# Banded attention: turned score products split into two 64-key halves

## What was changed

Each turned product of A1 had 128 key columns as weights and 64 queries moving. It becomes two products of 64 key columns each, with the same 64 queries moving, one into the output partitions 0 to 63 and one into 64 to 127. The turned products of A1 go from 512 to 1024. Their weights then have the shape of those of the plain products (32 rows, 64 columns); nothing else is changed.

```diff
@@ scores_turned
                             else:
                                 for w in range(2):
                                     lo = (2 * qt + w) * WIN
-                                    ins = pe.matmul(o[:, w * WIN:(w + 1) * WIN], k16[par][sl, g, lo:lo + P],
-                                                    q16[sl, par, g, lo:lo + WIN], start=False, stop=True,
-                                                    skip_group_check=True)
+                                    for half in range(2):
+                                        at = half * WIN
+                                        ins = pe.matmul(o[at:at + WIN, w * WIN:(w + 1) * WIN],
+                                                        k16[par][sl, g, lo + at:lo + at + WIN],
+                                                        q16[sl, par, g, lo:lo + WIN], start=False, stop=True,
+                                                        skip_group_check=True)
                         ins.then_inc(s["st"], 1)
```

## The program it belongs to

```python
def _L1_attn_ref(x, Wqkv, bqkv, Wout, bout):
    H = 16
    WIN = 64
    B, S, D = x.shape
    d = D // H
    pads = WIN // 2
    C = WIN
    N = S // C
    L = C + WIN - 1
    qkv = (x @ Wqkv.T + bqkv).reshape(B, S, 3, H, d).transpose(2, 0, 3, 1, 4)
    q, k, v = (qkv[0], qkv[1], qkv[2])
    kp = jnp.pad(k, ((0, 0), (0, 0), (pads, pads), (0, 0)))
    vp = jnp.pad(v, ((0, 0), (0, 0), (pads, pads), (0, 0)))
    ...
    scores = jnp.einsum('bhncd,bhnld->bhncl', qc, kb) / np.sqrt(d).astype(np.float32)
    band = (j >= c) & (j < c + WIN)
    scores = jnp.where(band, scores, -jnp.inf)
    attn = jax.nn.softmax(scores, axis=-1)
    o = jnp.einsum('bhncl,bhnld->bhncd', attn, vb).reshape(B, H, S, d)
```

## Baseline

| | before |
|---|---|
| median of 3 runs | 835.67 us (835.39 to 836.44) |
| profiled execution, its own time | 830.35 us |
| its span | 828.5 us |
| mean granted TensorE clock | 0.96 |
| TensorE busy (matmuls) | 758.8 us, 92% |
| VectorE, ScalarE, GpSimd busy | 520.7, 397.1, 405.2 us |
| share of TensorE in the chain that ended last | 69% |

### Profiler output for the unedited kernel

One profiled execution on the slowest core, in us unless ns is written; L12 is line 12 of the kernel. 1 busy time (PEld: TensorE's weight loads), 2 busy tenths in 40 slices (PEclk: granted clock), 3 DMA queues, 4 the chain that ended last, 5 costly groups with the idle time before them and its releaser, 6 DMA issues.

```text
span 828.5 us, 21710 instructions
## 1 busy us (share of the span) xinstructions
PE 758.8 (92%) x8278; PEld 580.5 (70%) x8288; DVE 520.7 (63%) x1496; ACT 397.1 (48%) x738; POOL 405.2 (49%) x379
## 2 busy tenths in 40 slices
PE   4998988999999998989998899589999999998994
PEld 3887865666767766878873788457777777646884
DVE  5878875677776673788883354376555666643541
ACT  3455422777777763344420455145555555404441
POOL 3522340577776665634654133225444448752554
PEclk9999998799999996999999999899999999989998
DMA  8310870000000000400002111200000000021331
GB/s 269 105 46 29 321 242 1 1 3 2 3 2 2 2 3 4 150 27 27 14 14 80 37 45 47 70 1 3 4 2 2 3 2 2 19 85 37 43 43 10
DMA packets 20231, 37.29 MB, mean 45 GB/s; under 512 B 5033, under 2 KB 15026, under 8 KB 19618
## 3 DMA queue, kind: packets, MB, share of 16 engines
q1 hardware_dynamic: 14464, 29.44, 10.8%
q0 software_dynamic: 5072, 4.68, 2.8%
q10 hardware_dynamic: 594, 1.78, 0.6%
HBM read 30.16 MB, written 14.63 MB: 54 GB/s over the span
## 4 chain that ended last, share of the span: by engine, by line
PE 69%; DVE 11%; issue 8%; ACT 4%; DMA 3%; POOL 2%; SPq 1%; POOLq 0%; DVEq 0%; ACTq 0%
PE PS L1689 6%; PE PS L1487 6%; PE PS L1588 5%; PE PS L2002 4%; PE PS L1488 4%; PE PS L1489 4%; PE PS L1696 4%; PE PS L1776 4%; PE PS L1780 3%; PE PS L1718 3%; PE PS L1983 3%; PE PS L1985 3%; PE PS L1984 3%; PE PS L1483 2%; PE PS L1724 2%
## 5 line engine op out<-in xcount | busy, mean ns | idle before, releaser
L660 POOL TENSOR_TENSOR big<-stage,big 128x512 f16<-128x512 f32 x160 | 183.7, 1164 | 109.5 <-ACT stage L855 109.0
L851 ACT ACTIVATE big<-PS 128x512 f16<-128x512 f32 x160 | 95.6, 597 | 47.2 <-PE PS L1747 35.2
L1283 DVE TENSOR_REDUCE mpad<-PS 128x4 f16<-128x512 f32 x96 | 66.8, 697 | 65.3 <-PE PS L1724 53.4
L855 ACT ACTIVATE stage<-PS 128x512 f32<-128x512 f32 x160 | 95.9, 599 | 7.0 <-POOL big L660 6.8
L1689 PE MATMUL PS<-masksb,identb 128*128 128x512 bf16 x256 | 88.0, 390 | 2.9 <-DVE mpad L1283 1.1
L1588 PE MATMUL PS<-w,big 128*128 128x128 f32 x576 | 80.0, 282 | 10.0 <-DVE big L1173 9.9
L1588 PEld LDWEIGHTS PS<-w,big 128*128 128x128 f32 x576 | 72.1, 193 | 20.0 <-DVE big L1173 15.5
L1139 DVE SCALAR_TENSOR_TENSOR residual<-PS,cw,residual 128x128 f32<-128x128 f32 x288 | 80.5, 342 | 4.5 <-PE PS L1588 4.5
L798 ACT ACTIVATE big<-PS,b 128x512 f32<-128x512 f32 x72 | 49.3, 685 | 68.1 <-PE PS L1489 65.5
L498 POOL TENSOR_TENSOR rstd<-ve,halfpow 128x4 f32<-128x4 f32 (+1 forms) x32 | 28.3, 885 | 94.3 <-DVE ve L1253 59.0
L837 ACT ACTIVATE stage<-PS 128x512 f16<-128x512 f32 x64 | 38.2, 597 | 75.2 <-PE PS L1489 55.0
(11 more groups left out here) (253 smaller groups left out, 1818.2 us busy)
## 6 DMA issues: line engine op xcount, KB each, us to landing
xs_dram<-in_c_zero SPq DMA_DIRECT2D x8, 1032.0 KB, 19.9
stage<-in_w SPq DMA_DIRECT2D x8, 512.0 KB, 3.6
last_row<-in_w_last SPq DMA_DIRECT2D x8, 512.0 KB, 3.5
q<-xs_dram SPq DMA_DIRECT2D x46, 64.5 KB, 1.8
v<-in_w SPq DMA_DIRECT2D x1, 2048.0 KB, 8.2
big<-in_wqk SPq DMA_DIRECT2D x2, 512.0 KB, 5.3
out_x<-residual SPq DMA_DIRECT2D x1, 1024.0 KB, 4.0
stage<-in_w ACTq DMA_DIRECT2D x1, 896.0 KB, 7.9
```

Source lines behind the costliest of these rows:

```text
L660: pool.tensor_tensor(prob16[1][:, at_r, :, :], prob[:, r % 2, :, :], prob16[0][:, at_r, :, :], ALU.subtract).then_inc(s["pl"], 1)
L851: act.activation(prob16[0][:, (NR * par + r) % 8, :, :], sc, ACT.Exp)
L855: act.activation(prob[:, r % 2, :, :], sc, ACT.Exp).then_inc(s["pf"], 1)
L1283: dve.tensor_reduce(dst, PS[:, r % 2, :].rearrange("p (g k) -> p g k", g=G), AX.X, ALU.max, negate=True).then_inc(s["mx"], 1)
```

## Measured

The kernel now needs 1.2% less time.

The changed kernel takes 827.05 us in the median of 11 runs, the kernel before 836.44 us beside it: a ratio of 0.9876 (95% interval 0.9836 to 0.9916), so it is faster; the medians are 9.4 us apart. Timed again beside other runs of the kernel before, it took 824.93 us against 834.88 us, a ratio of 0.9911 (0.9867 to 0.9955). The medians are of all runs, the ratios and intervals only of those within about 1.5% of the fastest run of their kernel, so a ratio is not the quotient of the two medians. The two intervals overlap between 0.9867 and 0.9916, a gain of 0.8% to 1.3%, or 7 to 11 us. The forecast was 831.0 us, a gain of about 5 us.

A forecast was written before the change was run, and what follows sets the result against it. TensorE's order of work was taken to bound the banded attention; 36 pairs give -5.8 us and 28 lone groups +0.8 us, in sum -5.0 us, so 831.0 us was predicted, within 828.3 to 835.2 us.

The forecast's parts named there:

- That TensorE sets the time there: Middle of the banded attention: TensorE is busy 20.00 of 20.00 us, so its order of work sets the time.
- The feared loss to waits for ScalarE and GpSimd: At the burst of rounds, some of the 5.0 us gain may be lost to waits for these engines.
- That plain and turned groups would overlap: Banded attention: neighbours of one shape in different slots should begin to overlap, as in the causal attention, 10 ns apart.
- The time of a pair: Banded attention: a plain and a turned group take about 0.52 us, 0.16 us less than now, in 36 pairs.
- the pause behind: After a pair in the banded attention: some 0.1 us until the next shape begins.
- The 16 ns: Pace between starts of products with 64-column weights, applied to a pair's 24 products in banded attention: 0.39 us.
- The price of the halves: 28 lone turned groups of the banded attention: 0.36 us in place of 0.33 us each, +0.8 us.
- the rival by which each half would cost 30 ns: Banded attention: lone groups grow 0.24 us, pairs 0.07 us, 9 us in all, about 845 us; slower given 0.10.

## Afterwards

### Why the direction was right and the size was wrong

**The main cause.** Each score is computed twice, by a group of plain products (queries on the output partitions) and a group of turned ones (keys on the output partitions); a pair is one of each, next to each other in the order. The change makes the kernel faster because the weights of the turned products now have the shape of the plain ones, 32 rows by 64 columns, so that a plain and a turned group that stand next to each other and lie in different slots of 32 rows run side by side on the array. Such a pair takes 0.40 us in place of 0.68 us, and there are 36 of them: 10.1 us. With the pairs moved into the same slot and the products still split, a pair takes 0.60 us; the period, the time from one item (a sequence of 256 rows) to the next in the steady middle of the phase, is then 20.96 us, against 21.46 us before and 20.17 us with the change. So 0.20 us of the 0.28 us are overlap, and 0.08 us are the pause at the change of shape that is gone, less the little that the halves cost. With the slots moved and nothing split a pair stays at 0.68 us. Both conditions are needed: one shape, and different slots. That the shapes are alike counts here, and not that they are 64 columns wide: in the causal attention both kinds have 32 rows by 128 columns, and a pair of 4 and 4 products takes 0.33 us there, with starts that alternate.

The Trainium skill, page "TensorEngine Tiling (Array Packing)", section Key Properties, says that changing the tiling mode drains the engine and that different tiles can load weights and multiply in parallel. The traces agree with both: in one slot, the last plain and the first turned start are 0.14 us apart when the shape changes and 0.05 us when it does not; in different slots, plain and turned starts alternate within 0.03 us once the shape is the same.

**That TensorE sets the time there: right.** In the middle of the banded attention it was busy for 20.00 of 20.00 us before and after, and the whole of 1.28 us per item (five pairs that gain 0.28 us, three lone turned groups that lose 0.04 us) arrived in the period (1.29 us). The feared loss to waits for ScalarE and GpSimd did not come there.

**That plain and turned groups would overlap: right.** It was read from the causal attention of the kernel before, where both kinds have one shape and their starts alternate.

**The time of a pair: this step failed.** The forecast was 0.52 us for a pair: 0.39 to 0.45 us for 24 products at 16 ns, or with the plain ones first at 27 ns, and 0.1 us for the pause behind. It measured 0.40 us. The term that was mis-sized is the first, the time of the 24 products; the pause behind was 0.12 us. The 16 ns had been read from the weighted-value products, which use all 128 rows; a lone split group does start its products at that pace ((0.44 - 0.19) / 15 = 17 ns, with the 0.19 us that one lasts). But products in two slots don't share one pace: the 24 of a pair start within 0.28 us (638.43 to 638.64 + 0.26 - 0.19 = 638.71), 12 ns apart on average. A pair costs what its longer group costs alone, 0.37 us, and 0.03 us more. The kernel before already had a case of this. In its causal attention a pair took 0.33 us (203.20 to 203.53), and a lone group of four there takes 0.32 us:

```profile
217.13 0.39 PE L1747 MATMUL PS<-q,xn 32*128 32x128 f16 x4
217.45 0.38 PE L1487 MATMUL PS<-xTh,wqkh 128*128 128x256 f32 x1
```

Read that way, the second group is nearly free, and the forecast for a pair would have been 0.36 us, not 0.52 us. The error of 0.12 us in 36 pairs is 4.3 us; less 0.01 us in each of the 28 lone groups it is all that lay between the 5.0 us forecast and the 9.0 us that the trace gives.

**The price of the halves: right within 0.01 us.** A lone turned group was forecast at 0.36 us in place of 0.33 us and measured 0.37 us. With only the 28 lone groups split, the kernel showed no gain (ratio 1.0011, 0.9962 to 1.0059) and its period grew from 21.46 to 21.57 us. A lone group that grows by 0.04 us and not by 0.24 us also rules out the rival by which each half would cost 30 ns, which would have made the kernel about 9 us slower.

**The clock.** The two profiled spans differ by 10.6 us, but 6.2 us of that arose ahead of the changed code, where the granted clock was 0.63 in one execution and 0.96 in the other between 140 and 160 us. A second profile of the changed kernel had 0.66 there, so this was no effect of the change. Within the banded attention a fall to half clock took back 3.95 us of one item in the first profile of the changed kernel: 25.31 us in place of the 21.36 us of the same item in the second. The interval of the timed runs, the comparison of runs at one mean clock (6.6 to 10.5 us) and the period of an item (9.0 us in all) agree on the size. What makes the clock fall at one place in one execution and at another in the next was not settled.

### What to carry to other kernels

Small products that contract over 32 rows gain when their neighbour in the order has weights of the same rows and columns and lies in another slot of rows; it can pay to split a product for that, even into twice as many, unless lone groups far outnumber the pairs (here 0.28 us gained in each of 36 pairs, 0.04 us lost in each of 28 lone groups). Price such a pair by the longer of the two groups alone, and not by the number of products at one pace; the two pairs of forms measured here, 32 by 64 and 32 by 128, both came within 0.03 us of that. Take the size of a small effect from a steady period in the trace at full clock, and not from the difference of two spans.

### What the hardware showed beyond that

Products in one slot with 64-column weights and 64 columns moving, written in turn to the output partitions 0 to 63 and 64 to 127, start 17 ns apart; where a group of them runs beside the plain products of another slot, the starts of both together are 12 ns apart. The Trainium skill, page "TensorE: Matmul & The Clock Gate", section "Wait — 56ns, not 53.3ns?", states that starts never come closer than about 25 ns, however few columns move; the traces here show closer starts in both cases, so for products that alternate between parts of the array the measurement decides.

In the same slot, too, the groups close up once they have one shape: the last plain product starts at 649.20 us (649.00 + 0.41 - 0.21, the duration of one), and the first turned one at 649.25 us. With unlike shapes that distance was 0.15 us in different slots (647.14 + 0.41 - 0.21 = 647.34, and 647.49) and 0.14 us in the same slot (651.50 + 0.41 - 0.21 = 651.70, and 651.84).

In different slots the products do not even start in the order of the program. The code issues all eight plain products ahead of all sixteen turned ones, and nothing in it interleaves them; yet after the change the first turned product starts at 638.46 us, 0.03 us behind the first plain one and ahead of the last plain ones, which start at 638.62 us and later.
